# A graph-aggregation and two-expert feed-forward kernel: paced loads, 14 dense blocks, transposed bf16 one-hots, routing inside the branches

## The chip, the cores and the metric

The kernel runs on one core of one Trainium2 chip. The metric is the device time of one execution in microseconds (us). Three runs of the kernel before took 537.51, 539.44 and 539.79 us, median 539.44. The engines are TensorE (PE, with PEld for its weight loads), VectorE (DVE), ScalarE (ACT), GpSimd (POOL) and SyncE (SP); a "queue" is the order in which one engine issues its work.

## The reference

There are 3125 nodes with 256 features and 50000 edges, sorted by destination. Cut to what is computed:

```python
msgs = layernorm(x)[src] * edge_weight[:, None]
x = x + segment_sum(msgs, dst, 3125) @ gnn_weight
z = layernorm(x)                     # the input of the feed-forward part
logits = mean(z, axis=0) @ Wr + br   # one routing decision for all nodes
w = softmax(softmax(logits) * scale) # scale: capacity / expected load, at most 1
top_w, top_i = top 2 of w; top_w = softmax(top_w)
ffn = sum over the 2 experts e of top_w[e] * (gelu(z @ W1[e] + b1[e]) @ W2[e] + b2[e])
x = x + layernorm(ffn + z) * gamma + beta
```

## The kernel before

All matrices are kept as a rounded part and a rest ("high" and "low"), and a product is three matmuls: high by high, high by low, low by high. The nodes are cut into 25 blocks of 125. The work has four stages.

**Prologue.** `y = layernorm(x) @ gnn_weight` is made for the 25 blocks. SP loads x in five batches of 5 blocks, and each batch from the third on waits for the batch two before it. For each block b, TensorE transposes x (`turn_x`, L784, into ps_t or ps_d) and multiplies (`time_x`, L793, into one of three ps_adj buffers), ACT copies the transposed x (`keep_xt`, L572) and writes the high part of y (`high_y`, L578), DVE writes the low part (`low_y`, L1021). `time_x(b)` waits for `low_y(b - 3)`. SP stores y to a table in DRAM in six parts as they are ready (L379). Beside this the edges are found: DVE counts heads (L995) to get a row index h_idx; POOL gathers five groups of segments (`find_segments`, L484), ACT casts them (L586) and DVE counts in them (`count_segment`, L1028 to L1033); POOL gathers the edges (`find_edges`, L491), ACT casts them, TensorE turns them, and ACT and DVE place them (`keep_slots`, `floor_blocks`, `place_slots`). Two dictionaries named `among`, one for ACT and one for DVE, say after which block each of these steps stands. At the end DVE checks that every edge was found; the flag decides between the normal branch and a general one that is not taken here.

**Aggregation.** 13 blocks are "dense": for each, TensorE builds a 3125 x 125 adjacency out of one-hot products (`map_bank`, L829: 25 tiles in 7 banks, two instructions a tile) and multiplies it with all 25 blocks of y (`sum_dense`, L840: 75 matmuls of 256 columns). 12 blocks are "sparse": POOL gathers the rows of y from the table, 17 chunks of 128 edges a block (L510, one indirect DMA a chunk, a ring of 9 buffers), and TensorE multiplies each chunk with a window of weights (`sum_chunk`, L855: 3 matmuls). The stage is laid out in `steps = BANKS * (DENSE + 1)` = 98 steps; a step has one bank of maps, a seventh of a dense sum and its share of the 204 chunks (`chunks_by`, from step 4 on). Per bank DVE writes a bf16 one-hot (`lo_bf`, L1107) that ACT casts to f32 (`lo_hot`, L648), and the product `pair_hot` (L1112); after the maps ACT and DVE write the high and low adjacency (L657, L1122). Each finished block is added to x, normalised and turned (`make_x1`, `norm_z`, `turn_z` L867, `high_z` L678, `low_z` L1168) and stored.

**Routing.** After the branch DVE, ACT and TensorE compute the routing in a chain of small operations (from L1266). SP loads three spans of z and x back, then reads top_i and loads the experts' W1 in four parts (L438) and W2.

**Feed-forward.** 9 spans of 3 blocks; `block1` (L924), the gelu on ACT, the rest of it on DVE (L1314), `tile2` (L940), a normalisation and the store. The first span needs W1 split into high (ACT, L724) and low (DVE `low_w1`, L1255).

## Time and profile before

| | |
|---|---|
| median of 3 runs | 539.44 us |
| the profiled execution, its own time | 538.34 us |
| its span, first to last instruction | 536.5 us |
| mean granted TensorE clock | 0.957 of full speed |
| prologue | 0 to about 60 us |
| first gather of the aggregation | 65.72 us |
| aggregation | about 61 to 353 us |
| routing and the wait for W1 | about 353 to 378 us |
| feed-forward | about 378 to 536.5 us |

The profiled execution's time is 1.84 us above its span. Busy shares are averages over stages with different limits, so each stage is read by itself. Times in the rows are us from the start of the span unless marked ns.

### The profile page before, as it was taken

To read this page: it belongs to the slowest core of one execution; us is meant where nothing else is said; L and a number is where in the kernel's file an instruction comes from. 1 tells how busy PE (TensorE), PEld (TensorE's weight loads), DVE (VectorE), ACT (ScalarE), POOL (GpSimd) and SP (SyncE) were. 2 spreads that over 40 slices of the span, in tenths; PEclk is the share of its full clock that TensorE was granted. 3 is DMA by queue.
4 is the path that set the end of the run, shared out by engine and by line. 5 is a ranking of instruction groups with operands and counts; after the bars stand their busy time and mean duration, and the time that the engine had idled before them with its cause. 6 is when DMAs were issued, how large, how long until landed. Compare 5 with 4: busy or idle time off the path is not lost.

```text
span 536.5 us, 9819 instructions
## 1 busy us (share of the span) xinstructions
PE 464.5 (87%) x3501; PEld 446.7 (83%) x3501; DVE 410.9 (77%) x1065; ACT 246.3 (46%) x586; POOL 297.4 (55%) x260
## 2 busy tenths in 40 slices
PE   3776669899999999999999999831789999999993
PEld 2665668899989999999999999820789999999993
DVE  6676795868978989897888996224855789988975
ACT  1575443435354454454544452131584544544542
POOL 4530077777777777777777777600602235533432
PEclk9998799989999999999999999985699999999998
DMA  8954566787776878877777878839990011000112
GB/s 181 191 189 154 163 195 188 218 251 211 251 231 205 263 228 250 245 226 236 236 225 225 265 210 270 237 103 272 327 279 2 2 30 30 29 23 9 29 30 68
DMA packets 45270, 93.56 MB, mean 174 GB/s; under 512 B 6028, under 2 KB 27731, under 8 KB 45219
## 3 DMA queue, kind: packets, MB, share of 16 engines
q0 software_dynamic: 17296, 54.84, 34.9%
q1 hardware_dynamic: 27923, 38.07, 24.3%
q8 instruction: 29, 0.48, 0.4%
q14 instruction: 22, 0.18, 0.1%
HBM read 73.63 MB, written 19.25 MB: 173 GB/s over the span
## 4 chain that ended last, share of the span: by engine, by line
PE 67%; DVE 11%; DMA 9%; issue 4%; ACT 4%; POOL 3%; SPq 0%; DVEq 0%; POOLq 0%; ACTq 0%; PEldq 0%
PE ps_d L840 18%; PE ps_s L855 11%; PE ps_adj L829 11%; PE ps_adj L924 8%; PE ps_d L940 6%; PE ps_s L940 6%; DMA raw<-table,s_idx 4%; PE ps_t L924 3%; POOL raw L510 3%; DMA seg_i<-in_dst_dram,h_idx 2%; DMA w_raw<-in_L_ffn_W_dram 2%; PE ps_adj L793 1%; PE ps_t L867 1%; DVE w_l L1255 1%; DVE n_stats L1007 1%
## 5 line engine op out<-in xcount | busy, mean ns | idle before, releaser
L510 POOL DMA_INDIRECT raw<-table,s_idx x204 | 218.1, 1069 | 96.6 <-issue 80.0
L840 PE MATMUL ps_d<-y_rows,adj 125*125 125x256 f32 x975 | 137.3, 288 | 1.1 <-DVE adj L1122 1.1
L840 PEld LDWEIGHTS ps_d<-y_rows,adj 125*125 125x125 f32 x975 | 121.1, 187 | 1.7 <-DVE adj L1122 1.7
L855 PE MATMUL ps_s<-raw,win_wgt 128*125 128x256 f32 x612 | 92.6, 285 | 8.6 <-DMA raw<-table,s_idx 6.6
L829 PE MATMUL ps_adj<-pair_hot,lo_hot 128*125 128x125 f32 x650 | 89.3, 280 | 6.7 <-DVE pair_hot L1112 4.2
L855 PEld LDWEIGHTS ps_s<-raw,win_wgt 128*125 128x125 f32 x612 | 80.2, 187 | 12.1 <-DMA raw<-table,s_idx 8.0
L829 PEld LDWEIGHTS ps_adj<-pair_hot,lo_hot 128*125 128x125 f32 x650 | 82.0, 196 | 8.0 <-issue 6.0
L657 ACT CAST adj<-ps_adj 125x500 fp32r<-125x500 f32 (+1 forms) x91 | 52.9, 582 | 76.1 <-PE ps_adj L829 75.9
L648 ACT CAST lo_hot<-lo_bf 128x500 f32<-128x500 bf16 (+1 forms) x91 | 51.3, 564 | 47.3 <-DVE lo_bf L1107 46.9
L1122 DVE TENSOR_TENSOR adj<-ps_adj,adj 125x500 fp32r<-125x500 f32 (+1 forms) x91 | 56.2, 618 | 19.1 <-ACT adj L657 18.8
L1314 DVE TENSOR_TENSOR h_l<-h_x,h_h 128x378 fp32r<-128x378 f32 (+1 forms) x72 | 53.7, 748 | 19.0 <-ACT h_x L738 18.2
L1107 DVE TENSOR_TENSOR lo_bf<-iota_b,d_lo 128x500 bf16<-128x500 bf16 (+1 forms) x91 | 56.1, 617 | 0.4
L1112 DVE TENSOR_TENSOR pair_hot<-blk_hot,rel_wgt 128x500 f32<-128x500 bf16 (+1 forms) x91 | 56.1, 617 | 0.0
L924 PE MATMUL ps_adj<-zt,w_h 128*128 128x378 f32 (+1 forms) x216 | 47.3, 342 | 7.9 <-DVE w_l L1255 6.7
L735 ACT ACTIVATE h_h<-ps_adj,b_s 128x378 fp32r<-128x378 f32 (+1 forms) x54 | 30.1, 557 | 43.9 <-PE ps_adj L924 43.5
L528 POOL TENSOR_TENSOR res<-res,bias_b 125x768 f32<-125x768 f32 (+1 forms) x9 | 17.5, 1946 | 58.1 <-DVE bias_b L1309 32.1
L539 POOL TENSOR_TENSOR y_out<-w_raw,gb 125x768 f32<-125x768 f32 x7 | 12.9, 1842 | 61.6 <-DVE w_raw L1360 61.6
L924 PEld LDWEIGHTS ps_adj<-zt,w_h 128*128 128x128 f32 x216 | 38.2, 197 | 9.2 <-issue 8.4
L793 PE MATMUL ps_adj<-gw_mid,xt 128*125 128x256 f32 x100 | 29.4, 423 | 4.4 <-DVE y_rows L1021 1.6
L738 ACT ACTIVATE h_x<-ps_adj,b_s 128x378 f32<-128x378 f32 (+1 forms) x54 | 30.0, 555 | 6.3 <-DVE h_l L1314 5.9
L1168 DVE TENSOR_TENSOR z_ring<-ps_t,z_ring 128x252 fp32r<-128x252 f32 x25 | 10.5, 420 | 27.0 <-ACT z_ring L678 26.9
L924 PE MATMUL ps_adj<-zt,w_l 128*128 128x378 f32 (+1 forms) x108 | 27.8, 340 | 0.0
(218 smaller groups left out, 673.7 us busy)
## 6 DMA issues: line engine op xcount, KB each, us to landing
z_cols<-z_ring SPq DMA_DIRECT2D x25, 252.0 KB, 5.1
zt<-z_cols SPq DMA_DIRECT2D x8, 756.0 KB, 10.2
table<-y_rows SPq DMA_DIRECT2D x4, 1120.0 KB
raw<-table,s_idx POOLq DMA_INDIRECT x204, 4.2
x_ring<-in_x_dram SPq DMA_DIRECT2D x25, 125.0 KB
x_rows<-x_ring SPq DMA_DIRECT2D x25, 125.0 KB
x_in_sb<-in_x_dram SPq DMA_DIRECT2D x5, 560.0 KB
x_sb<-x_rows SPq DMA_DIRECT2D x8, 336.0 KB
```

What stands on the lines that cost most here:

```text
L510: pool.indirect_dma_start(out=raw[:, c % RING, :, :].rearrange("p h d -> p (h d)").bitcast(F32), out_offset=None, in_=table, in_offset=bas ...
L648: act.copy(lo_hot[:, u % 3, 0:n, :], lo_bf[:, u % 3, 0:n, :]).then_inc(lo_set, 1)
L657: act.copy(to.rearrange("p k (t d) -> p t k d", d=TILE), ps_adj[u % 3][0:BLK, 0:n * BLK].rearrange("p (t k d) -> p t k d", t=n, d=TILE)).t ...
L829: mm = pe.matmul(ps_adj[u % 3][0:BLK, t * BLK:t * BLK + BLK], lo_hot[:, u % 3, t, :], pair_hot[:, u % 3, t, :, :].rearrange("p k d -> p (k ...
L840: mm = pe.matmul(ps_d[i % 2][0:BLK, 0:dim], adj[0:BLK, i % 2, a, b, :], y_rows[0:BLK, b, y, :], start=(b == 0 and n == 0), stop=(b == bloc ...
L855: mm = pe.matmul(ps_s[g % 2][0:BLK, 0:dim], win_wgt[:, j, w, REACH:REACH + BLK], raw[:, c % RING, y, :], start=(j == 0 and n == 0), stop=( ...
L924: mm = pe.matmul(ps_hidden[m % 4][:, 0:PAD * (hi - lo)].rearrange("p (t n) -> p t n", n=PAD), wt[:, e, k, f * P:f * P + P], zt[:, lo:hi, z ...
L940: mm = pe.matmul(ps_sum[(SPAN_TILES * b + j) % 4][0:BLK, 0:dim], h[:, b, m, j * PAD:j * PAD + BLK], wt[:, m // FB, m % FB, :], start=(n == ...
L1107: dve.tensor_tensor(lo_bf[:, u % 3, 0:n, :], iota_b[:, :].unsqueeze(1).to_broadcast([P, n, BLK]), d_lo[:, at].unsqueeze(2).to_broadcast([P ...
L1112: dve.tensor_tensor(pair_hot[:, u % 3, 0:n, :, :], blk_hot[:, i % 2, own, :].unsqueeze(3).to_broadcast([P, n, blocks, TILE]), rel_wgt[:, i ...
L1122: dve.tensor_tensor(adj[0:BLK, i % 2, 1, :, at].rearrange("p k (t d) -> p t k d", d=TILE), ps_adj[u % 3][0:BLK, 0:n * BLK].rearrange("p (t ...
L1314: dve.tensor_tensor(h_l[:, b, m, 0:cols], h_x[:, m % 2, 0:cols], h_h[:, b, m, 0:cols].bitcast(F32), ALU.subtract).then_inc(h_low, 1)
```

## The change

- SP issues gw first, then two blocks of x with a semaphore of their own (`x_first`), then three; further batches of five wait for TensorE's transposes (`x_turned` 1, 5, 10, 15), and stores to the table stand between them.
- DVE's preparing casts stand ahead of the wait for the heads. h_idx is made for group 0 first. ACT's casts of heads and segments are gone: DVE compares the int32 data itself. Several roundings through f32 are gone, and the counting of placed edges is done once for all groups (`count_found`) and not per group. Both `among` dictionaries are new; `make_hots(0)` stands after block 16 and `make_hots(1)` after block 22.
- `DENSE = 14`: 14 dense and 11 sparse blocks, so 105 steps and 187 chunks.
- lo_bf, blk_hot, rel_hot and rel_wgt have the tile as their innermost index; two bf16 tables (lo_row, blk_row), copied by POOL, take the place of a broadcast row. lo_hot and pair_hot keep their layout.
- The routing is a function `route()` on PE, ACT and DVE that is called at the end of each branch, and `fetch_first` does so on SP, with fewer loads ahead of W1.

The core of the diff:

```diff
-DENSE = 13
+DENSE = 14
+X_FIRST = 2
-            lo_bf = sb1("lo_bf", [P, 3, BANK, BLK], BF16)
+            lo_bf = sb1("lo_bf", [P, 3, BLK, BANK], BF16)
-            blk_hot = sb1("blk_hot", [P, 2, TILES, blocks], BF16)
-            rel_hot = sb1("rel_hot", [P, TILES, TILE], BF16)
-            rel_wgt = sb1("rel_wgt", [P, 2, TILES, TILE])
+            blk_hot = sb1("blk_hot", [P, 2, blocks, TILES], BF16)
+            rel_hot = sb1("rel_hot", [P, TILE, TILES], BF16)
+            rel_wgt = sb1("rel_wgt", [P, 2, TILE, TILES])
...
+            load_rows(0, X_FIRST, x_first)
+            load_rows(X_FIRST, 5, x_in[0])
+            sp.wait_ge(x_turned, 1)
+            load_rows(5, 10, x_in[1])
+            sp.wait_ge(x_turned, 5)
+            load_rows(10, 15, x_in[2])
+            store_rows(0, 5)
+            sp.wait_ge(x_turned, 10)
+            load_rows(15, 20, x_in[3])
+            store_rows(5, 10)
+            sp.wait_ge(x_turned, 15)
+            load_rows(20, 25, x_in[4])
...
+            def fetch_first():
...
+                fetch_z(0)
+                fetch_x1(0)
+                fetch_x1(1)
+                sp.wait_ge(route_v, ROUTE_TOP)
...  (the four loads of W1, as before)
+                fetch_z(1)
...  (the two loads of W2)
             with sp.If(flag > 0):
                 pass_blocks([e[2] for e in ends])
+                fetch_first()
...
-                act.copy(lo_hot[:, u % 3, 0:n, :], lo_bf[:, u % 3, 0:n, :]).then_inc(lo_set, 1)
+                act.copy(lo_hot[:, u % 3, 0:n, :].rearrange("p t l -> p l t"), lo_bf[:, u % 3, :, 0:n]).then_inc(lo_set, 1)
...
-                dve.tensor_tensor(lo_bf[:, u % 3, 0:n, :], iota_b[:, :].unsqueeze(1).to_broadcast([P, n, BLK]),
-                                  d_lo[:, at].unsqueeze(2).to_broadcast([P, n, BLK]), ALU.is_equal).then_inc(lo_made, 1)
+                dve.tensor_tensor(lo_bf[:, u % 3, :, 0:n], lo_row[:, :, 0:n],
+                                  d_lo[:, at].unsqueeze(1).to_broadcast([P, BLK, n]), ALU.is_equal).then_inc(lo_made, 1)
...
                 dve.tensor_tensor(pair_hot[:, u % 3, 0:n, :, :],
-                                  blk_hot[:, i % 2, own, :].unsqueeze(3).to_broadcast([P, n, blocks, TILE]),
-                                  rel_wgt[:, i % 2, own, :].unsqueeze(2).to_broadcast([P, n, blocks, TILE]),
-                                  ALU.mult).then_inc(hot_made, 1)
+                                  blk_hot[:, i % 2, :, own].rearrange("p k t -> p t k").unsqueeze(3).to_broadcast(
+                                      [P, n, blocks, TILE]),
+                                  rel_wgt[:, i % 2, :, own].rearrange("p d t -> p t d").unsqueeze(2).to_broadcast(
+                                      [P, n, blocks, TILE]), ALU.mult).then_inc(hot_made, 1)
...
                     for q, b in ended(s - 1):
                         scale_z(q, b)
+                route()
             with dve.Else():
```

Three places where instructions move. First SP's queue at the start of the program; x_in_sb is the input x, gw_sb the graph weight, table the store of y. Before:

```order
L364 DMA heads_i<-in_heads_dram 128x200
L370 DMA x_in_sb<-in_x_dram 112x5x256
L370 DMA x_in_sb<-in_x_dram 13x5x256
L373 DMA gw_sb<-in_L_gnn_weight_dram 128x2x256
L370 DMA x_in_sb<-in_x_dram 112x5x256
L370 DMA x_in_sb<-in_x_dram 13x5x256
L370 DMA x_in_sb<-in_x_dram 112x5x256
```

Now, on the same queue:

```order
L378 DMA heads_i<-in_heads_dram 128x200
L379 DMA gw_sb<-in_L_gnn_weight_dram 128x2x256
L367 DMA x_in_sb<-in_x_dram 112x2x256
L367 DMA x_in_sb<-in_x_dram 13x2x256
L367 DMA x_in_sb<-in_x_dram 112x3x256
L367 DMA x_in_sb<-in_x_dram 13x3x256
L367 DMA x_in_sb<-in_x_dram 112x5x256
```

The weight stands ahead of x, and x begins with two blocks.

Second, DVE in the prologue, after the first block; seg_t and at_i are the counting in the segments, n_stats and n_mv the statistics of the second batch. Before:

```order
L1021 SCALAR_TENSOR_TENSOR y_rows<-ps_adj,n_rstd,y_rows 125x256
L1028 TENSOR_SCALAR seg_t,c_cnt<-seg_f,thr 125x250
L1032 TENSOR_TENSOR at_f<-c_cnt,off 125x1
L1033 CAST at_i<-at_f 125x1
L1021 SCALAR_TENSOR_TENSOR y_rows<-ps_adj,n_rstd,y_rows 125x256
L1028 TENSOR_SCALAR seg_t,c_cnt<-seg_f,thr 102x250
L1032 TENSOR_TENSOR at_f<-c_cnt,off 102x1
L1033 CAST at_i<-at_f 102x1
L1007 BN_STATS n_stats<-x_in_sb 125x6 x5
L1011 BN_AGGR n_mv<-n_stats 125x2 x5
L1021 SCALAR_TENSOR_TENSOR y_rows<-ps_adj,n_rstd,y_rows 125x256
```

Now:

```order
L1079 TENSOR_SCALAR seg_t,c_cnt<-seg_i,thr 125x250
L1083 TENSOR_TENSOR at_i<-c_cnt,off 125x1
L1072 SCALAR_TENSOR_TENSOR y_rows<-ps_adj,n_rstd,y_rows 125x256
L1079 TENSOR_SCALAR seg_t,c_cnt<-seg_i,thr 102x250
L1083 TENSOR_TENSOR at_i<-c_cnt,off 102x1
L1072 SCALAR_TENSOR_TENSOR y_rows<-ps_adj,n_rstd,y_rows 125x256
L1079 TENSOR_SCALAR seg_t,c_cnt<-seg_i,thr 125x250
L1083 TENSOR_TENSOR at_i<-c_cnt,off 125x1
L1072 SCALAR_TENSOR_TENSOR y_rows<-ps_adj,n_rstd,y_rows 125x256
L1058 BN_STATS n_stats<-x_in_sb 125x6 x5
L1062 BN_AGGR n_mv<-n_stats 125x2 x5
```

The first count moves ahead of the first block's low part, each count has one instruction less, and the second batch's statistics stand one block later.

Third, SP after the aggregation; zt and x_sb are the spans of z and x, w_raw the experts' weights. Before, outside the branch:

```order
L426 DMA zt<-z_cols 128x1512
L428 DMA x_sb<-x_rows 112x3x256
L428 DMA x_sb<-x_rows 13x3x256
L426 DMA zt<-z_cols 128x1512
L428 DMA x_sb<-x_rows 112x3x256
L428 DMA x_sb<-x_rows 13x3x256
L426 DMA zt<-z_cols 128x1512
L428 DMA x_sb<-x_rows 112x3x256
L428 DMA x_sb<-x_rows 13x3x256
L434 TENSOR_LOAD top_i
```

Now, inside the branch:

```order
L430 DMA x_sb<-x_rows 13x3x256
L430 DMA x_sb<-x_rows 112x3x256
L430 DMA x_sb<-x_rows 13x3x256
L442 TENSOR_LOAD top_i
```

and behind the loads of W1, with the end of the branch as the last row:

```order
L446 DMA w_raw<-in_L_ffn_W_dram 128x2x256
L424 DMA zt<-z_cols 128x1512
L450 DMA w_raw<-in_L_ffn_W_dram 128x4x256 x2
L455 UNCONDITIONAL_BRANCH
```

One span of z and two of x stand ahead of the read of top_i where three of each stood; the second span of z moves behind W1, and SP leaves the branch only after W2.

## Rows read from the trace of the kernel before

**Rows 1.** The page's first part: engine, busy us, share, instructions.
```profile
PE 464.5 (87%) x3501; PEld 446.7 (83%) x3501; DVE 410.9 (77%) x1065; ACT 246.3 (46%) x586; POOL 297.4 (55%) x260
```

**Rows 2.** Busy time by stretch: length, engines with instructions, granted clock, DMA share, GB/s.
```profile
15.00:60.00 45.00, 31.84 (x158) 24.71 (x156) 33.00 (x134) 27.32 (x80) 11.67 (x7) 0.96 0.62 170
60.00:110.00 50.00, 40.83 (x297) 38.52 (x298) 37.12 (x77) 19.57 (x42) 34.83 (x32) 0.91 0.69 201
110.00:330.00 220.00, 214.43 (x1825) 212.04 (x1825) 188.44 (x421) 104.54 (x264) 170.43 (x160) 1.00 0.79 237
330.00:353.00 23.00, 20.69 (x165) 19.47 (x163) 6.86 (x21) 4.09 (x15) 12.81 (x14) 1.00 0.73 219
353.00:378.00 25.00, 3.41 (x14) 1.66 (x14) 9.36 (x42) 7.50 (x25) 0.00 (x0) 0.59 0.71 210
```

**Rows 3.** Chain of waits, first 75 us: start, us, what.
```profile
7.91 8.56 DMA seg_i<-in_dst_dram,h_idx
...
59.47 0.41 DVE y_rows L1021
...
60.24 4.10 DMA table<-y_rows
```

**Rows 4.** Timeline of the prologue's start and the first gather; idle before in brackets.
```profile
11.55 0.66 DVE L1085 SCALAR_TENSOR_TENSOR gw_mid<-ps_d,gw_sb 128x512 f32<-128x512 f32 x1
12.27 0.92 PEld L793 LDWEIGHTS ps_adj<-gw_mid,xt 128*125 128x125 f32 x3 [2.09 <-DVE gw_mid L1085]
12.27 1.22 PE L793 MATMUL ps_adj<-gw_mid,xt 128*125 128x256 f32 x2 [1.37 <-DVE gw_mid L1085]
...
14.88 0.48 DVE L1021 SCALAR_TENSOR_TENSOR y_rows<-ps_adj,n_rstd,y_rows 125x256 fp32r<-125x256 f32 x1 [2.57 <-ACT y_rows L578]
...
65.72 0.98 POOL L510 DMA_INDIRECT raw<-table,s_idx  x1 [33.67 <-issue]
```

**Rows 5.** Timeline of TensorE in the middle of the aggregation.
```profile
156.63 1.66 PE L840 MATMUL ps_d<-y_rows,adj 125*125 125x256 f32 x12
158.12 0.87 PE L855 MATMUL ps_s<-raw,win_wgt 128*125 128x256 f32 x6
158.83 1.03 PE L829 MATMUL ps_adj<-pair_hot,lo_hot 128*125 128x125 f32 x8
159.63 0.60 PE L840 MATMUL ps_d<-y_rows,adj 125*125 125x256 f32 x3
```

**Rows 6.** Timeline of TensorE at the start of the aggregation.
```profile
61.17 6.59 PE L829 MATMUL ps_adj<-pair_hot,lo_hot 128*125 128x125 f32 x32 [4.21 <-DVE pair_hot L1112]
...
105.94 0.62 PE L855 MATMUL ps_s<-raw,win_wgt 128*125 128x256 f32 x3 [1.04 <-DMA raw<-table,s_idx]
108.28 1.00 PE L855 MATMUL ps_s<-raw,win_wgt 128*125 128x256 f32 x3 [1.72 <-DMA raw<-table,s_idx]
```

**Rows 7.** Waits from 110 to 330 us: total us, times, longest.
```profile
DVE z_ring L1168 <- ACT z_ring L678: 20.1, 16, 3.5
POOL raw L510 <- PE ps_s L855: 13.9, 42, 1.3
...
DVE adj L1122 <- ACT adj L657: 7.6, 12, 1.5
```

**Rows 8.** Groups by shape, busy us, mean ns; then two lines' minimum/median/maximum ns.
```profile
L1107 DVE TENSOR_TENSOR lo_bf<-iota_b,d_lo 128x500 bf16<-128x500 bf16 x78 | 52.5, 673 | 0.4
L1112 DVE TENSOR_TENSOR pair_hot<-blk_hot,rel_wgt 128x500 f32<-128x500 bf16 x78 | 52.4, 672 | 0.0
...
L1097 DVE TENSOR_TENSOR blk_hot<-iota_b,d_blk 128x625 bf16<-128x625 bf16 x13 | 10.5, 804 | 0.0
...
L593 ACT CAST e_f<-e_raw x5: 515/520/547, 28.8 to 41.2; 125x256 f32<-125x256 int32 x2, 102x256 f32<-102x256 int32 x2, 75x256 f32<-75x256 int32 x1
...
L586 ACT CAST seg_f<-seg_i x5: 395/400/409, 16.5 to 24.4; 125x250 f32<-125x250 int32 x2, 102x250 f32<-102x250 int32 x2, 75x250 f32<-75x250 int32 x1
```

**Rows 9.** Chain of waits from 353 to 384 us.
```profile
357.70 3.48 issue
...
368.35 8.61 DMA w_raw<-in_L_ffn_W_dram
...
378.69 5.17 DVE w_l L1255 x3
```

More of the change, by code:

```diff
@@ L1039, in place_slots @@
                     dve.wait_ge(wgt_kept, g + 1)
-                    rel = d_rel_f[:, 0:n]
-                    tick(dve.tensor_tensor(rel, d_raw[:, 1, at], tile_f[:, at], ALU.subtract))
-                    dve.tensor_copy(d_rel[:, at], rel)
-                    tick(dve.tensor_scalar(found_t[:, 0:n], rel, float(TILE), None, ALU.is_lt))
+                    dve.tensor_tensor(d_rel[:, at], d_raw[:, 1, at], tile_f[:, at], ALU.subtract)
+                    h = [h for h in range(NGR) if groups[h][0] == "dense"].index(g)
@@ L1063, in place_slots @@
-                dve.wait_ge(slots, g + 1)
-                if kind == "dense":
-                    h = [h for h in range(NGR) if groups[h][0] == "dense"].index(g)
-                    dve.wait_ge(floored, 3 * h + 3)
-                    dve.tensor_copy(d_blk[:, at], d_tmp[:, 2, 0:n])
-                    dve.scalar_tensor_tensor(out=d_lo[:, at], in0=d_tmp[:, 2, 0:n], scalar=-float(BLK),
-                                             in1=d_raw[:, 0, at], op0=ALU.mult, op1=ALU.add).then_inc(placed, 1)
```

446 lines of the change are left out of this document (232 added, 214 removed).

## The prediction

> **What bounds the kernel now.** I read the page's busy shares first, then the busy time by stretch, then the chain of waits at both ends of the aggregation, and last the timeline of TensorE in its middle. Over the whole span TensorE is busy for 87% and DVE for 77% [rows 1], but the stretches differ [rows 2]. From 15 to 60 us no engine is full: TensorE 31.8, DVE 33.0, ACT 27.3 of 45 us, and the DMA engines are at 0.62. This is a chain through three engines in which each holds up the others. From 110 to 330 us TensorE is busy for 214.4 of 220 us at full clock, and POOL waits for it for 13.9 us in all [rows 7], so the middle is TensorE's. From 60 to 110 us TensorE waits for gathers [rows 6], and from 353 to 378 us nothing big runs: it is the routing chain and the load of W1.
>
> The sum is made against the profiled execution: span 536.5 us, its own time 538.34 us, which is 1.1 us under the median of the three runs shown, 539.44.
>
> **The prologue.** The first low part of y starts at 14.88 us [rows 4], the last ends at 59.47 + 0.41 = 59.88 [rows 3]. So 24 blocks take 45.0 us, 1.87 a block. Two things change.
>
> The start. gw_mid ends at 12.2 us [rows 4] and the first products wait for it. Now gw is issued ahead of x and only two blocks of x are needed for the first transposes; DVE's casts run while the heads are in flight. What is then late is the statistics of all five first blocks, about as now, and the first count of segments, which stands ahead of the first low part and so waits for the first gather of segments. That gather takes 8.56 us from issue to landing [rows 3] while all of x is being loaded; with the later batches held back I take 4 to 6 us, and it is issued about 1.8 us earlier because one count stands ahead of it and not five. I take the first low part at 12.4 us: 2.5 us earlier, bounds 0 and 4.
>
> The pace. DVE's 33.0 us in the stretch lose about 3 us (one instruction less per count, the found-counts in one pass, the casts of d_rel and d_blk). If DVE were never held up, 30 us would be left; at today's ratio of busy to time (33.0 / 45.0 = 0.73) it would be 41 us. TensorE needs 31.8 us at its present clock, ACT loses five casts of 0.40 us [rows 8]. The data moved in the stretch are 170 GB/s by 45 us = 7.7 MB, which at the 237 GB/s of the middle [rows 2] take 32 us, so DMA is no shorter either. I take 37 us, nearer to the free run, since the steps on all three engines stand earlier than their data are late. That is 8 us less. Together the last low part comes 10.5 us earlier; bounds: 1 us (pace as now, minus DVE's work) and 17 us (30 + 2.5 + the make_hots that no longer stand among the last blocks).
>
> Behind it nothing changes: the last store lands 4.10 us after its issue [rows 3] and the first gather follows at 65.72 [rows 4]. The whole aggregation hangs on that gather, so I carry **-10.5 us** over in full. SP's loads of x now stand behind waits on TensorE, and behind those wait the stores of the table. A late batch would hold up TensorE, but each is released four blocks or more before its use, some 5 us.
>
> **14 dense blocks.** The 12 dense matmuls run from 156.63 to 158.12, 0.124 us each; six chunk matmuls 0.71 us, 0.118 each; eight map instructions 0.80 us, 0.10 each [rows 5]. A dense block costs 75 x 0.124 + 50 x 0.10 = 14.3 us, a sparse one 51 x 0.118 = 6.0 us. Swapping one gives **+8.3 us** on TensorE, in the stretch where TensorE is full. All of it is on the path.
>
> Back comes what TensorE loses to gathers. A step asks for 204 / 94 = 2.17 chunks now and 187 / 101 = 1.85 then. POOL's 160 gathers in 220 us are 1.375 us each with the waits; without the 13.9 us of waits for TensorE 1.29. So a step of gathers takes 2.8 us against TensorE's 3.00 (156.63 to 159.63) now, and 2.4 against 3.00 - 0.32 x 0.355 = 2.89 then. The ring fills early, and the waits at 104 to 109 us, 2.8 us plus a map at half speed behind them [rows 6], fall inside its lead. The first dense sum comes one chunk earlier, 1.3 us. At the end, from 330 to 353 us, TensorE is idle for 2.3 us [rows 2], part of it for gathers. I take **-4 us**, bounds -1 and -7.
>
> **The one-hots.** Two opposite effects on DVE. lo_bf (673 ns) and blk_hot (804 ns) [rows 8] now have all three operands in bf16 with neighbours in a row. No row shows such an operation faster, so lo_bf lies between 673 ns and, halving all but the smallest overhead, about 350; I take 400. pair_hot (672 ns) now reads its f32 weight at steps of 25 words where it read runs of five. The nearest row is ACT's cast of edge data at steps of three words: 520 ns for 256 elements against 400 for 250 in a row [rows 8], so 0.46 ns more per element, 0.23 us for 500: 0.90 us. The far row is w_l, three operations of 512 elements in 5.17 us beside POOL's additions [rows 9]: 1.72 us. I take 1.1. On ACT the write of lo_hot takes the same step; ACT is busy for 104.5 of 220 us and hides even a doubling.
>
> Is DVE the bound then? From 110 to 330 us it waits for 27.7 us [rows 7], so it is taken for 192 us in 73 steps: 2.62 us a step. Less 0.27 for lo_bf and 0.05 for blk_hot is 2.30; TensorE's step is 2.89. So 0.59 us is spare, and pair_hot may reach about 1.3 us before DVE sets the pace. At 1.1 us DVE is 92% taken against 87% now, and steps with a window on top will make TensorE wait a little: **+1.5 us**, bounds -3 (DVE lighter, 5.6 us of TensorE's idle time shrink) and +35 (pair_hot at 1.72 us: 0.42 over the spare time, times the 84 full banks of 14 blocks).
>
> The Trainium skill, "VectorE: DVE Perf Modes" (Mode 2x_1P), says that tensor_tensor yields two results a cycle when every operand is 16-bit and adjacent; no row before shows one. By that lo_bf would be near 0.4 us. The skill's "Vector Engine (DVE) Microarchitecture Reference" (Measured stream behaviour on trn2) speaks against the change: a port runs at full rate only on pairs of adjacent 4-byte words; one source hopping at every element measured 1.73 ns per column against 1.05, and small steps of 24 words on both sources or on the output 2.50. As estimates pair_hot would be 1.0 or 1.4 us by it, and the sum would be 1 us lower or about 7 us higher. The row on e_f agrees in direction.
>
> **The routing.** At 357.70 the chain has 3.48 us of issue [rows 9], in which DVE goes from the branch to the first routing operation and has nothing to wait for. With the routing inside the branch this goes: -3.1 us. W1 lands 8.61 us after its issue, behind three spans of z and x (128 x 1512 and 125 x 768 words each, 3.5 MB in all). Now 1.5 MB stand ahead of it. At the 237 GB/s of the middle [rows 2] 2.0 MB less are 8 us, but a load does not land in less than some 4 us (the table's store took 4.10 [rows 3], and W1 is 1 MB), so I take 3 us off its flight. SP issues it 3 us earlier. W1 would be there 6 us earlier. But the jump out of the branch is now taken behind low_w1(0): 3 us in which DVE does not start low_w1(1 to 3), which are on the chain with 5.17 us [rows 9]. They are slow because POOL adds beside them, and part of POOL's additions now fall into the jump. TensorE's and ACT's jumps lie beside the load. I take **-5 us**, bounds -2 and -8. Past it the feed-forward is unchanged.
>
> **Sum.** 538.34 - 10.5 + 8.3 - 4 + 1.5 - 5 = 528.6, so 529 us.
>
> The Trainium skill, "Runtime: NRT & Kernel Launch" (Instruction fetch mechanics), has it that a taken branch outside the current pages costs a fetch before execution goes on. The 3.48 us agree; by that rule alone the fetch is moved and not removed, and the sum would be 2 to 3 us higher if nothing on DVE hid it.
>
> **The rivals.**
> - *DVE becomes the bound.* The place is pair_hot in every step, the price 0.1 us of it above 1.3 us costs 84 x 0.1 = 8.4 us, decided from 1.3 us on. At 1.45 us: 529 - 1.5 + 12.6, and 3 for the gaps at the steps with a window, = 543 us, slower than before. For it: DVE is the second busiest engine, 188 of 220 us [rows 2], and the far row. Against: the near row. 17%.
> - *The prologue does not shorten.* The chain is held by latencies between the engines and not by order or loads; with 1 to 3 us in place of 10.5 the time is 537 us. For it: the idle parts are spread over all three engines. Against: DMA waits and counts stood in the chain. 13%.
> - *All engines run free.* The prologue ends at its busy time, 17 us earlier, the ramp gives 6 and DVE gets lighter: 538.34 - 17 + 8.3 - 6 - 2 - 6 = 516 us; a milder case is 520. 18%.
> - My forecast, with its own range 522 to 535: 52%.
>
> **Chances.** About 0.5% (2.7 us) is what a measurement of this kernel can tell from no change. My forecast and the free run are faster; of the slow prologue some 4 in 13 stay within 0.5%, and of the DVE case some 4 in 17. Faster 0.78, same 0.09, slower 0.13. Range 516 to 542.
>
> **What would show it.** In the profile after: the last low part near 49 us and the first gather near 55; the middle with TensorE at 97% and steps of 2.9 us; pair_hot between 0.9 and 1.3 us and lo_bf near 0.4; no wait for gathers after the first two dense blocks; no issue time ahead of the first routing operation, but some 3 us of it on DVE before low_w1(1). It is wrong if DVE is busy without gaps and TensorE waits for pair_hot or adj in the middle, or if the first gather is later than 62 us.

## The result, and the profile after

The changed kernel takes 535.29 us, median of 7 runs (533.74 to 536.43); the kernel before took 539.44 on the same chip (7 runs, 537.51 to 540.94). The ratio is 0.992, 95% interval 0.990 to 0.994: faster by 0.8%, some 4 us, where I forecast 10. The direction was right; the size was not, and neither were most of its terms. 535.3 lies just outside the 522 to 535 of my own forecast, and inside the whole range of 516 to 542.

The profiled execution has a span of 533.5 us against 536.5. Three events cut it into four stretches: POOL's first gather, the last turn of z on TensorE (the end of the aggregation), and the first `tile2`, where the feed-forward has got going. The same cut serves for all kernels below; the last column is the span less the third event. Each row is one profiled execution. Six kernels (after, and a, b, d, f and g below) have the same prologue but for the one-hots' layout and number; their first gathers start at 62.1 to 64.7 us, and their last low parts of y at 56.6 to 58.3, so a difference of 1 or 2 us in the first column can be the execution and not the edit.

| kernel | first gather | to last turn of z | to first tile2 | to the end |
|---|---|---|---|---|
| before | 65.72 | 290.8 | 38.7 | 141.3 |
| after | 62.75 | 294.8 | 35.6 | 140.3 |
| difference | -3.0 | +4.0 | -3.1 | -1.0 |

The page's first part, after:

```profile
PE 470.3 (88%) x3575; PEld 454.3 (85%) x3575; DVE 434.2 (81%) x1062; ACT 290.1 (54%) x595; POOL 301.6 (57%) x246
```

Busy time by stretch, with the columns of [rows 2]:

```profile
15.00:60.00 45.00, 31.07 (x152) 24.40 (x153) 29.54 (x106) 25.12 (x69) 10.09 (x6) 0.92 0.70 202
60.00:110.00 50.00, 42.80 (x334) 41.29 (x333) 44.39 (x84) 29.74 (x49) 38.11 (x31) 0.93 0.64 181
110.00:330.00 220.00, 213.98 (x1826) 211.58 (x1825) 207.70 (x426) 136.42 (x267) 171.14 (x145) 1.00 0.73 218
330.00:353.00 23.00, 22.70 (x192) 22.36 (x191) 9.35 (x25) 5.78 (x17) 12.83 (x13) 1.00 0.70 214
353.00:378.00 25.00, 8.06 (x31) 5.62 (x29) 10.88 (x46) 10.89 (x31) 4.21 (x3) 0.60 0.68 205
```

From 15 to 60 us DVE's work fell from 33.0 to 29.5 us, and yet the stretch is not shorter: the DMA engines went from 0.62 to 0.70 busy, and TensorE's clock fell from 0.96 to 0.92. In the middle DVE went up from 188.4 to 207.7 us, ACT from 104.5 to 136.4, while TensorE is as full as it was.

The prologue in the chain of waits and in DVE's line of low parts (minimum/median/maximum ns, first and last start), answering to [rows 3] and [rows 4]:

```profile
9.27 6.30 DMA seg_i<-in_dst_dram,h_idx
...
58.16 3.20 DMA table<-y_rows
...
62.75 5.65 DMA raw<-table,s_idx
```
```profile
L1072 DVE SCALAR_TENSOR_TENSOR y_rows<-ps_adj,n_rstd,y_rows x25: 450/483/484, 12.1 to 57.3; 125x256 fp32r<-125x256 f32 x25
```

The first low part starts 2.8 us earlier, at 12.1 for 14.88. The transfer of 6.30 us in the chain is the third group's, issued at 9.27. The first group's is issued at 5.89 us (7.91 before), and its count waits for nothing when DVE comes to it, behind the statistics (timeline of DVE):

```profile
11.20 0.19 DVE L1068 RECIPROCAL n_rstd<-n_dev 125x5 f32<-125x5 f32 x1 [0.37 <-ACT n_dev L598]
11.31 0.43 DVE L1079 TENSOR_SCALAR_CACHE_REDUCE seg_t<-seg_i,thr 125x250 f32<-125x250 int32 x1
```

The last low part starts at 57.3, so from the first start to the last 24 blocks take 45.2 us; before it was 44.5, with the last start at 59.4. The table's last store lands after 3.20 us for 4.10 [rows 3]: -2.8 + 0.7 - 0.9 makes the 3.0 of the first gather. This is where TensorE stands the longest (timeline of TensorE and DVE; [idle before <- what ended it]):

```profile
42.96 1.17 DVE L1151 TENSOR_TENSOR pair_hot<-blk_hot,rel_wgt 128x500 f32<-128x500 bf16 x1
...
44.05 0.48 DVE L1072 SCALAR_TENSOR_TENSOR y_rows<-ps_adj,n_rstd,y_rows 125x256 fp32r<-125x256 f32 x1
...
44.79 1.72 DVE L1058 BATCH_NORM_STATS2 n_stats<-x_in_sb 125x6 f32<-125x256 f32 x5
46.54 0.45 DVE L1062 BATCH_NORM_AGGREGATE n_mv<-n_stats 125x2 f32<-125x6 f32 x5
...
50.25 0.15 DVE L1119 TENSOR_REDUCE found_sum<-found 128x1 f32<-128x2 f32 x1
...
50.55 0.19 PE L852 MATMUL ps_d<-ones,found_sum 128*1 128x1 f32 x2 [4.56 <-DVE found_sum L1119]
50.67 1.99 PE L826 MATMUL ps_adj<-gw_mid,xt 128*125 128x256 f32 x4
```

DVE has make_hots(0) (pair_hot is its last piece), a placing, five statistics and the found count in one pile. TensorE has nothing to do for 4.6 us until found_sum (2.92 us at the same place before), and its next four matmuls take 1.99 us, where they take 1.03 at full clock. The window of these two microseconds has a granted clock of 0.54, near the lower of its two levels (1.2 of 2.4 GHz):

```profile
50.60:52.60 2.00, 2.00 (x7) 1.49 (x7) 0.20 (x1) 0.00 (x0) 0.00 (x0) 0.54 1.01 330
```

TensorE also waits three times for the cast edges e_f, 4.8 us in all; the longest of these stops stands ahead of a stretch (36.5 to 40.9 us) with a granted clock of 0.61. Before it was 4.2 us in five waits.

```profile
36.54 0.39 PE L805 MATMUL ps_s<-ident,e_f 100*128 100x100 f32 x2 [2.43 <-ACT e_f L619]
```

In the middle, the waits that answer to [rows 7], and the groups by shape that answer to [rows 8]:

```profile
POOL raw L543 <- PE ps_s L889: 14.4, 31, 1.2
...
DVE z_ring L1208 <- ACT z_ring L704: 6.5, 10, 1.1
...
PE ps_d L874 <- DVE adj L1162: 3.6, 4, 1.2
```
```profile
L543 POOL DMA_INDIRECT raw<-table,s_idx x145 | 173.2, 1195 | 49.2 <-issue 34.7 <-PE ps_s L889 14.4
...
L1151 DVE TENSOR_TENSOR pair_hot<-blk_hot,rel_wgt 128x500 f32<-128x500 bf16 x65 | 78.1, 1201 | 0.0
L674 ACT CAST lo_hot<-lo_bf 128x500 f32<-128x500 bf16 x65 | 72.3, 1112 | 35.2 <-DVE lo_bf L1146 34.9
...
L1146 DVE TENSOR_TENSOR lo_bf<-lo_row,d_lo 128x500 bf16<-128x500 bf16 x65 | 31.0, 476 | 0.4
```

lo_bf fell to 476 ns as hoped, pair_hot rose to 1201. What I had not looked at is the first row: a gather's issue on POOL takes 1195 ns in the mean, and 1073 in the same view of before.

The routing, from the chain of waits:

```profile
359.42 3.79 DMA z_cols<-z_ring
...
369.07 5.04 DMA w_raw<-in_L_ffn_W_dram
...
374.76 4.73 issue
379.48 2.00 DVE w_l L1239
```

The issue time ahead of the first routing operation is gone, as forecast, but SP now waits for the store of z_cols (3.79 us), and the jump out of the branch is 4.73 us on the chain where I had 3. The three w_l behind it take 3.19 us where they took 5.17.

### The profile page after: what moved, and what is told of

Its sections match the earlier page's. It is cut to its first block, busy times and chain, and to the rows that moved or that the text cites. A ratio compares the mean times of both kernels' runs of the same rounds, so it can differ in the third digit from the quotient of the medians.

```text
span 533.5 us, 9961 instructions
## 1 busy us (share of the span) xinstructions
PE 470.3 (88%) x3575; PEld 454.3 (85%) x3575; DVE 434.2 (81%) x1062; ACT 290.1 (54%) x595; POOL 301.6 (57%) x246
## 4 chain that ended last, share of the span: by engine, by line
PE 60%; DVE 21%; ACT 6%; DMA 5%; issue 5%; POOL 1%; SPq 1%; DVEq 0%; POOLq 0%; ACTq 0%
PE ps_d L874 15%; PE ps_adj L961 9%; PE ps_s L889 8%; PE ps_adj L863 8%; PE ps_d L977 6%; PE ps_s L977 6%; DVE pair_hot L1151 5%; PE ps_t L961 3%; DVE adj L1162 2%; DVE lo_bf L1146 2%; PE ps_adj L826 2%; DMA raw<-table,s_idx 2%; DVE win_wgt L1183 1%; POOL raw L543 1%; DVE n_stats L1058 1%
## 5 line engine op out<-in xcount | busy, mean ns | idle before, releaser
L874 PE MATMUL ps_d<-y_rows,adj 125*125 125x256 f32 x1050 | 147.8, 288 | 3.6 <-DVE adj L1162 3.6
L874 PEld LDWEIGHTS ps_d<-y_rows,adj 125*125 125x125 f32 x1050 | 130.1, 186 | 4.5 <-DVE adj L1162 4.4
L674 ACT CAST lo_hot<-lo_bf 128x500 f32<-128x500 bf16 (+1 forms) x98 | 97.2, 994 | 47.0 <-DVE lo_bf L1146 46.6
L1151 DVE TENSOR_TENSOR pair_hot<-blk_hot,rel_wgt 128x500 f32<-128x500 bf16 (+1 forms) x98 | 106.3, 1084 | 0.0
L863 PE MATMUL ps_adj<-pair_hot,lo_hot 128*125 128x125 f32 x700 | 94.1, 275 | 7.1 <-ACT lo_hot L674 5.9
L889 PE MATMUL ps_s<-raw,win_wgt 128*125 128x256 f32 x561 | 86.7, 287 | 3.9 <-DMA raw<-table,s_idx 2.4
L683 ACT CAST adj<-ps_adj 125x500 fp32r<-125x500 f32 (+1 forms) x98 | 57.8, 590 | 46.1 <-PE ps_adj L863 45.8
L889 PEld LDWEIGHTS ps_s<-raw,win_wgt 128*125 128x125 f32 x561 | 75.3, 190 | 5.4 <-issue 3.6
L1146 DVE TENSOR_TENSOR lo_bf<-lo_row,d_lo 128x500 bf16<-128x500 bf16 (+1 forms) x98 | 45.9, 469 | 1.4 <-issue 0.9
L1232 DVE TENSOR_SCALAR res<-x_sb,z_rstd,z_shift 125x256 f32<-125x256 f32 x25 | 22.9, 969 | 4.8 <-DMA x_sb<-x_rows 4.5
```

Of the source, the lines that this page charges most:

```text
L674: act.copy(lo_hot[:, u % 3, 0:n, :].rearrange("p t l -> p l t"), lo_bf[:, u % 3, :, 0:n]).then_inc(lo_set, 1)
L683: act.copy(to.rearrange("p k (t d) -> p t k d", d=TILE), ps_adj[u % 3][0:BLK, 0:n * BLK].rearrange("p (t k d) -> p t k d", t=n, d=TILE)).t ...
L863: mm = pe.matmul(ps_adj[u % 3][0:BLK, t * BLK:t * BLK + BLK], lo_hot[:, u % 3, t, :], pair_hot[:, u % 3, t, :, :].rearrange("p k d -> p (k ...
L874: mm = pe.matmul(ps_d[i % 2][0:BLK, 0:dim], adj[0:BLK, i % 2, a, b, :], y_rows[0:BLK, b, y, :], start=(b == 0 and n == 0), stop=(b == bloc ...
L889: mm = pe.matmul(ps_s[g % 2][0:BLK, 0:dim], win_wgt[:, j, w, REACH:REACH + BLK], raw[:, c % RING, y, :], start=(j == 0 and n == 0), stop=( ...
L1146: dve.tensor_tensor(lo_bf[:, u % 3, :, 0:n], lo_row[:, :, 0:n], d_lo[:, at].unsqueeze(1).to_broadcast([P, BLK, n]), ALU.is_equal).then_inc ...
```

## The experiments

Two theories of mine stood at the start. **A**: the prologue's pace is set by the order in which the three engines take their work, and not by loads or busy time. **B**: the 14th dense block eats most of the gain, since TensorE is the bound in the middle. The rivals to A are the transfers; to B, that DVE's slower pair_hot does.

All times are medians of 4 runs (10 for i); the ratio is to the kernel before on the same chip. The last three columns are those of the table above, from one profiled execution each.

| kernel | us | ratio, 95% interval | first gather | to last turn | to tile2 |
|---|---|---|---|---|---|
| a: 13 dense | 547.3 | 1.015 (1.008 to 1.021) | 63.8 | 306.7 | 34.9 |
| b: weights in runs | 530.1 | 0.982 (0.976 to 0.988) | 62.8 | 290.5 | 36.1 |
| d: routing outside | 532.9 | 0.988 (0.982 to 0.994) | 63.0 | 295.0 | 32.8 |
| f: a and b | 526.2 | 0.977 (0.973 to 0.981) | 62.1 | 286.0 | 35.2 |
| g: b and d | 528.4 | 0.980 (0.976 to 0.984) | 64.7 | 288.8 | 33.2 |
| h: late check | 532.4 | 0.989 (0.985 to 0.993) | 58.5 | 296.0 | 35.6 |
| i: loads unpaced | 539.2 | 1.001 (0.999 to 1.003) | 66.1 | 295.5 | 35.9 |
| j: a, b, d, h | 519.8 | 0.965 (0.962 to 0.968) | 57.9 | 286.4 | 32.9 |
| k: j, statistics spread | 524.3 | 0.976 (0.972 to 0.980) | 61.7 | 285.3 | 33.1 |
| l: j, old lo_bf | 524.5 | 0.976 (0.972 to 0.980) | 60.2 | 289.0 | 33.1 |
| n: j, edges later | 518.1 | 0.962 (0.956 to 0.968) | 56.1 | 285.6 | 33.0 |

**a: 13 dense blocks.** `-DENSE = 14` `+DENSE = 13`.

> The changed kernel with 13 dense blocks (12 sparse) as before, all else as changed. Theory (my sum): the 14th dense block costs TensorE 14.3 - 6.0 = 8.3 us and brings back about 4 us of gather waits, of which most was already hidden; so about 4 us less than the changed kernel's 535.3: 531, and the middle of the stage still full of TensorE work. Rival (gathers bound with 13): POOL's gathers and the ring hold TensorE up again, the stage keeps its length, 534 to 537.

547.32 us, 12 us slower than with 14. The block does not eat the gain here, so theory B falls; the rival (gathers bound, 534 to 537) has the right mechanism and was too mild. The chain of waits from 110 to 330 us, summed by line, for a and then for after:

```profile
by line: POOL raw L543 17.7%; DMA raw<-table,s_idx 17.0%; PE ps_d L874 16.2%; PE ps_s L889 10.1%; PE ps_adj L863 9.8%; issue 7.1%; DVE pair_hot L1151 5.8%; DVE adj L1162 2.9%; DVE lo_bf L1146 2.4%; DVE win_wgt L1183 2.1%; ACT lo_hot L674 1.
```
```profile
by line: PE ps_d L874 26.1%; PE ps_adj L863 16.0%; PE ps_s L889 14.0%; DVE pair_hot L1151 10.7%; DVE adj L1162 5.4%; issue 5.3%; DVE lo_bf L1146 4.6%; DVE win_wgt L1183 3.3%; ACT lo_hot L674 2.3%; DVE win_hot L1171 2.0%; ACT z_ring L704 1.9
```

With 13 blocks a third of the chain is POOL's issues and their flight. POOL's mean issue is 1165 ns in this stretch (176.0 us in 151), with 0.30 us between two: 204 x 1.465 = 299 us, and the gathers took 296 (63.8 to 359.8). So the changed kernel could not have kept 13 dense blocks.

**b: the weights of pair_hot in runs of five.**

```diff
-            rel_wgt = sb1("rel_wgt", [P, 2, TILE, TILES])
+            rel_wgt = sb1("rel_wgt", [P, 2, TILES, TILE])
...
-                    dve.tensor_tensor(rel_wgt[:, i % 2, :, :], rel_hot[:, :, :],
+                    dve.tensor_tensor(rel_wgt[:, i % 2, :, :].rearrange("p t d -> p d t"), rel_hot[:, :, :],
...
-                                  rel_wgt[:, i % 2, :, own].rearrange("p d t -> p t d").unsqueeze(2).to_broadcast(
+                                  rel_wgt[:, i % 2, own, :].unsqueeze(2).to_broadcast(
```

> The changed kernel with rel_wgt alone back in the layout with runs of five neighbours (it is written through a turned view, 125 elements a block). pair_hot took 1199 ns in the changed kernel and 672 before. Theory (the f32 operand's step of 25 words costs it): pair_hot back to 650 to 750 ns; the time falls by 1 to 2 us, since TensorE waited for DVE only a few us in the middle: about 534. Rival (the bf16 operand blk_hot, now at steps of 25, costs it): pair_hot stays over 1.0 us and the time at 535.3. A third: DVE is what the stage waits for, then 530 or less.

530.06 us, more than the theory gave, and at the edge of the third case on record, that the stage waits for DVE. The same groups, of b:

```profile
L543 POOL DMA_INDIRECT raw<-table,s_idx x144 | 149.2, 1036 | 72.3 <-PE ps_s L889 46.5 <-issue 25.7
...
L1151 DVE TENSOR_TENSOR pair_hot<-blk_hot,rel_wgt 128x500 f32<-128x500 bf16 x66 | 44.4, 672 | 0.0
```

pair_hot is back at 672 ns although blk_hot still steps by 25, so only the f32 operand's step costs. TensorE's waits for DVE's adj in the stage fall from 3.6 us in all to 1.3. And POOL's issue is 1036 ns for 1195: DVE's operation lengthens it. The timeline of after shows the longest such pair, POOL beside pair_hot:

```profile
163.07 1.21 DVE L1151 TENSOR_TENSOR pair_hot<-blk_hot,rel_wgt 128x500 f32<-128x500 bf16 x1
163.10 2.01 POOL L543 DMA_INDIRECT raw<-table,s_idx  x1 [0.30 <-issue]
...
165.41 0.95 POOL L543 DMA_INDIRECT raw<-table,s_idx  x1 [0.30 <-issue]
...
165.66 0.54 DVE L1146 TENSOR_TENSOR lo_bf<-lo_row,d_lo 128x500 bf16<-128x500 bf16 x1
```

The issue that starts with pair_hot takes 2.01 us, the one without it 0.95. Over all 145 issues of after between 110 and 330 us, the 50 that share no time with a pair_hot take 0.99 us in the mean (0.94 to 1.29), the 51 that share 0.6 us or more with one 1.50.

The Trainium skill, "SBUF — State Buffer" (Who interferes with whom), says that VectorE and GpSimd contend only for one shared pair of ports, under an exclusive lock, and that a VectorE instruction with two inputs in SBUF contends with a GpSimd instruction that reads SBUF. The trace agrees for pair_hot. It does not show such a price for every operation of this kind: the issue at 165.41 runs across a whole lo_bf, which has two inputs in SBUF as well, in 0.95 us. The same section infers that descriptor generation is not what such an operation holds up; here it is the indirect issues that get longer, and which part of an issue waits, no run shows.

**f: 13 dense blocks and the runs.** Both edits.

> 13 dense blocks as before, with rel_wgt in runs of five (pair_hot 672 ns). With 13 dense and pair_hot at 1.2 us the stage was as long as POOL's gathers: 204 of 1.154 + 0.30 us = 297 us against 296 measured. Theory (the stepping pair_hot lengthens POOL's indirect issues, and only that made 13 dense slow): the mean gather falls to about 1.04 us, 204 x 1.34 = 273 us, TensorE sets the pace again, the stage is 280 to 284 us and the time 524 to 527, below the 530 of the same kernel with 14 dense. Rival (with 13 dense the other changes, or the latency of the gathers, keep it bound): 535 or more.

526.16 us: the theory, with a stage of 286.0 us where it had 280 to 284. With a light pair_hot 13 dense blocks are faster than 14 (0.977 against 0.982 of the kernel before, with intervals that overlap; 4.5 us in the stage, 286.0 and 290.5, and over all kernels of the table with a light pair_hot and the new lo_bf 285.3 to 286.4 for 13, 288.8 and 290.5 for 14), with the heavy one slower by 12. The chain by line is TensorE's again:

```profile
by line: PE ps_d L874 40.2%; PE ps_s L889 25.1%; PE ps_adj L863 23.5%; issue 2.8%; PE ps_t L901 2.2%; DVE win_wgt L1183 1.1%; ACT z_ring L704 1.1%; DVE lo_bf L1146 0.8%; DVE win_hot L1171 0.7%; DVE adj L1162 0.7%; DVE pair_hot L1151 0.6%; D
```

**l: lo_bf back in the old layout,** on top of j. The table lo_row goes back with it, and ACT's cast of lo_bf writes in a row again (609 ns).

```diff
-                dve.tensor_tensor(lo_bf[:, u % 3, :, 0:n], lo_row[:, :, 0:n],
-                                  d_lo[:, at].unsqueeze(1).to_broadcast([P, BLK, n]), ALU.is_equal)
+                dve.tensor_tensor(lo_bf[:, u % 3, 0:n, :], lo_row[:, 0:n, :],
+                                  d_lo[:, at].unsqueeze(2).to_broadcast([P, n, BLK]), ALU.is_equal)
```

> The four edits, with lo_bf and its row back in the old layout (DVE 673 ns and ACT 609 ns a bank, in place of 473 and 1108). Theory (neither engine sets the pace of the middle, but the first maps wait for ACT's lo_hot): TensorE waits about 2 us less at the first maps, DVE is busy for 0.2 us a bank more at no cost: 0 to 2 us less than with the four edits alone. Rival (the lighter DVE is what shortens the waits, so the new layout carries part of the gain): 2 to 5 us more.

524.45 us, 4.7 more than j: the rival. The stage is 2.6 us longer and the prologue 2.3. POOL's mean issue in the middle is 1068 ns with the old lo_bf and 1032 with the new. The shorter lo_bf leaves POOL more room; that this is the whole cause of the stage's 2.6 us is argued. The prologue's share wasn't followed up.

**d: routing behind the branch.** The calls of `route()` on PE, ACT and DVE and of `fetch_first()` on SP stand once, after the branch, with the new order of loads.

```diff
-                route()
             with dve.Else():
...
-                route()
+            route()
```

> The changed kernel with the routing, and SP's loads for it, behind the branch again, with the new short order of the loads ahead of W1. Theory (the jump is moved and not removed; what the stage won came from the shorter order of loads): about 3 us of issue come back ahead of col_sum, and the 5.9 us of issue ahead of low_w1(1) go: within 1 us of the changed kernel, 535 to 536. Rival (the place in the branch brings the gain, as my sum had it): 538 to 539.

532.89 us, and better than either expected: 2.4 us less than the changed kernel, where the theory had them within 1 us. The chain of d, where the last fence of the section above has after's:

```profile
359.12 3.55 issue
...
368.86 3.67 DMA w_raw<-in_L_ffn_W_dram
...
374.26 5.17 DVE w_l L1236 x3
```

From the last turn of z to the first tile2 it takes 32.8 us, and 35.6 with the routing inside. The same step shows in the six kernels of the table with the routing outside (32.8 to 33.2) and in six with it inside (34.9 to 36.1). So the shorter order of loads ahead of W1 brought 5.9 us (38.7 to 32.8), and the move into the branch took 2.8 back. Counted from the last turn of z, W1 is at ACT after 14.6 us in d and after 14.3 in after: 0.3 us earlier for all the moving, since SP has to wait for the store of z_cols first. And then the jump stands between the W1 rests on DVE. It is longer there: in DVE's timeline it is 5.91 us of issue time, where d has 3.19 ahead of the routing, and it falls while W1, W2 and the spans are in flight. That the transfers make it longer is argued.

**g: b and d together.** 

> rel_wgt in runs of five and the routing behind the branch again, 14 dense blocks. Each edit alone gave 530.1 and 532.9 against about 535 of the changed kernel. If they lie in different stages and add up: 527 to 528. If the gain of one was noise or both hang on one wait: 530.

528.40 us, and both stages show their gain; the first gather came 1.9 us later in the profiled run, for no edit of it, which is the scatter named above.

**e: the bare loop.** All edge work but the first count behind the loop over blocks, on all three engines; 25 blocks remain with their statistics and loads.

> The changed kernel with all work on the edges but the first count (casts, turns, counts, placing, the found check, the first two banks of one-hots) behind the loop over the 25 blocks on PE, ACT and DVE. The whole gets longer by 10 to 25 us; what counts is the loop by itself, from the first low part to the last, 45 us now. Theory (the order of the edge work between the blocks holds the loop up): the loop takes 27 to 32 us, 1.1 to 1.3 a block, with one short stop a batch for the statistics. Rival (loads of x and the transfer beside them, or the chain of latencies through the three engines, set the pace): it stays above 38 us, and the waits are for x_in or for y_rows and xt in every block.

```profile
L1071 DVE SCALAR_TENSOR_TENSOR y_rows<-ps_adj,n_rstd,y_rows x25: 452/484/485, 12.0 to 46.7; 125x256 fp32r<-125x256 f32 x25
```
```profile
32.90 0.48 DVE L1071 SCALAR_TENSOR_TENSOR y_rows<-ps_adj,n_rstd,y_rows 125x256 fp32r<-125x256 f32 x1 [0.28 <-ACT y_rows L611]
37.52 0.48 DVE L1071 SCALAR_TENSOR_TENSOR y_rows<-ps_adj,n_rstd,y_rows 125x256 fp32r<-125x256 f32 x1 [4.14 <-ACT y_rows L611]
```

The loop takes 34.7 us, 6.5 a batch where it runs free, and stops once for 4.1 us. The stop is TensorE's: it waits 2.10 us for the load of b1, which stands behind x in SP's queue, and its next four matmuls take 2.07 us, with a granted clock of 0.50 from 34.9 to 37.0 us. 34.7 us lies between the theory (27 to 32) and the rival (above 38). The edge work costs the loop 10 us; how much of that is its order and how much the work itself this run doesn't separate, since both are gone. 547.21 us (one run) is the price of doing the edges afterwards.

**h: the found check late.**

```diff
-                if b == 20:
+                if b == 23:
                     pe.wait_ge(b1_kept, 1)
                     pe.wait_ge(found_all, 1)
...
-                     15: [place_slots(3)], 16: [make_hots(0)], 17: [place_slots(4), stat_batch(4)],
-                     19: [scale_batch(4), count_found], 21: [set_flag], 22: [make_hots(1)]}
+                     15: [place_slots(3)], 17: [place_slots(4), stat_batch(4)], 19: [scale_batch(4)],
+                     20: [count_found], 22: [make_hots(0)], 24: [set_flag, make_hots(1)]}
```

> The changed kernel with the order at the prologue's end altered: make_hots(0) from after block 16 to after 22, the found-count from 19 to 20, TensorE's matmul of it from block 20 to 23, the flag to after block 24. Theory (DVE's pile of make_hots(0), placing, statistics and count ahead of block 20 stops TensorE for 2.9 and 4.6 us and puts it at half clock): the last low part ends 3 to 5 us earlier, at 53 to 55 us, the first gather at 58 to 60, the time 531 to 533. Rival (the same work only moves to later blocks, and the first maps wait for it): last low part at 57 as now or the gain is lost at the first maps, 535.

532.44 us; the last low part starts at 53.2 for 57.3, and the first gather at 58.47 for 62.75. Both are inside what the theory gave. The 2.9 us in the expectation are no stop of the changed kernel's TensorE; 2.92 us is what the kernel before waits for found_sum. The stage behind is 1.2 us longer, so 3 us are left in all.

**i: the loads of x unpaced.**

```diff
-            sp.wait_ge(x_turned, 1)
             load_rows(5, 10, x_in[1])
-            sp.wait_ge(x_turned, 5)
             load_rows(10, 15, x_in[2])
```

and so on, with the table's stores behind all loads.

> The changed kernel with all loads of x issued at the start, no wait for TensorE between them, the stores of the table behind them. Theory (loads don't set the pace of the loop, the order of the work does): the prologue's end moves by less than 1 us; the segment gathers take up to 2 us more, as before. 535 to 537. Rival (the paced loads come too late, above all the last batch, which stopped the bare loop for 4.1 us): the last low part 2 us or more earlier, 533 or less.

539.21 us, 4 more: neither. The chain's first transfer of segments, and the first count, which waits for the gather that POOL issued at 5.89 us:

```profile
9.27 9.97 DMA seg_i<-in_dst_dram,h_idx
...
16.77 0.47 DVE L1073 TENSOR_SCALAR_CACHE_REDUCE seg_t<-seg_i,thr 125x250 f32<-125x250 int32 x1 [5.11 <-DMA seg_i<-in_dst_dram,h_idx]
```

9.97 us in place of 6.30, and 5.11 us of waiting where the changed kernel has none. The first low part comes at 17.4 us, 5.3 later, and the loop is 2.2 us shorter, 43.0. So the pacing is worth its place through the segment gather beside the loads, and costs a little pace.

**k: statistics spread.** j, with one tile's `bn_stats` after each block for batches 2 to 4, the aggregate one block ahead of ACT's root as before (the text below says two), x released at the 3rd, 7th and 12th turn, and the edge order of n.

> The four edits and, in the prologue, what the waits point to: one tile's statistics after each block in place of five at once for batches 2 to 4, the aggregate two blocks ahead of ACT's root, TensorE's turns of the edges one or two blocks later, x released two or three blocks earlier. ACT waits for n_mv 6.3 us and TensorE for e_f 4.8 us in the loop now. Theory (order sets the loop): the last low part 3 to 5 us earlier than with the four edits alone, the time 3 to 5 us lower. Rival (the loop is at what the three engines can do in turn): within 1 us of it.

524.25 us, 4.5 more than j. A miss, and the timeline says why:

```profile
32.45 0.43 DVE L1226 BATCH_NORM_STATS2 n_stats<-x_in_sb 125x6 f32<-125x256 f32 x1 [6.75 <-DMA x_in_sb<-in_x_dram]
```

DVE now reaches the statistics of batch 3 before its load has landed. It waits for x for 10.0 us in 2, and ACT and TensorE stand for 6.0 and 6.1 us behind the first of them.

**o and p: the stores of the table's first 15 blocks moved behind the others,** in k and in j. These two take the transfers out of the loop and pay for them afterwards.

> k_spread_order with the stores of the table's first 15 blocks moved behind the others, so that the loads of x don't share the DMA engines and SP's queue with them; the first gather gets later by the 3.7 MB. Only the loop counts. In k DVE waited for x twice, 6.8 and 3.2 us. If the transfers set the loop's pace: both waits go and the last low part comes at 43 to 47 us in place of 56.9. If the order alone does: waits for x stay, over 52 us.

> j_four_edits with the same stores moved behind the others. Its loop ended at 53.2 us. If the order of the three engines' work sets the loop and the transfers are hidden in it: 52 to 53.5. If the transfers do: 49 or less.

DVE's low parts in k, o, j and p:

```profile
L1069 DVE SCALAR_TENSOR_TENSOR y_rows<-ps_adj,n_rstd,y_rows x25: 450/478/484, 12.3 to 56.5; 125x256 fp32r<-125x256 f32 x25
```
```profile
L1067 DVE SCALAR_TENSOR_TENSOR y_rows<-ps_adj,n_rstd,y_rows x25: 450/478/485, 12.2 to 48.7; 125x256 fp32r<-125x256 f32 x25
```
```profile
L1069 DVE SCALAR_TENSOR_TENSOR y_rows<-ps_adj,n_rstd,y_rows x25: 451/482/485, 12.3 to 52.7; 125x256 fp32r<-125x256 f32 x25
```
```profile
L1067 DVE SCALAR_TENSOR_TENSOR y_rows<-ps_adj,n_rstd,y_rows x25: 450/483/485, 12.2 to 52.8; 125x256 fp32r<-125x256 f32 x25
```

In j nothing moves (52.7 and 52.8): the transfers are hidden and the order sets the pace. In k 7.8 us go (56.5 to 48.7, where 43 to 47 was expected): with k's order the transfers set it, by the shared DMA engines or by the place of the loads in SP's queue, which these runs don't separate. 24 blocks in 36.5 us, the pace that I forecast, is there only when both are out of the way. (527.44 and 534.49 us in all, one run each.)

**j and n: the edits together.** j has 13 dense blocks, the runs, the routing outside and the late check; n moves the edge work in the prologue besides:

```diff
-            edges_after = {7: 0, 9: 1, 11: 2, 12: 3, 14: 4}
+            edges_after = {7: 0, 10: 1, 12: 2, 14: 3, 16: 4}
```

with ACT's casts, keeps and floors and DVE's placing one or two blocks later.

> The four edits that each helped, together: rel_wgt in runs, 13 dense blocks, routing behind the branch, the found check late. f (the first two) gave 526.2; the routing behind the branch was worth about 2 us, the late check about 3. If they add up: 520 to 522. If the 13 dense blocks leave the stage bound by gathers, an earlier prologue still moves everything forward, so the rival is only that one edit was noise: 524.

> The four edits with the edge work alone in the later order (TensorE's turns after blocks 7, 10, 12, 14, 16; ACT's casts, keeps and floors and DVE's placing moved with them), loads and statistics as in j_four_edits (519.8; last low part ends at 53.2). TensorE waits 4.8 us for e_f there. Theory (in-order waits for the edge work still cost the loop 3 us or more): last low part at 50 to 51, time 516 to 518. Rival (the loop is held by the transfers of x and the table, so a wait removed here comes back as one for x or for another engine): within 1 us of 519.8.

519.80 and 518.06 us: the four edits add up, and n's last low part starts at 50.8. n's gain over j is 1.9 us in the loop, and the 4.8 us for which j's TensorE waits for e_f are gone; the runs' ranges overlap (518.2 to 520.1 and 516.4 to 521.1), so it is seen in one trace each and not in the time. n is 3.8% faster than the kernel before and 3% faster than the changed one. Theory A holds for the changed kernel's order (h, n and p), and gives way to the transfers once the order is better (k and o).

## Why the prediction was wrong

**The start of the prologue: right.** 2.5 us earlier forecast, 2.8 measured. The first segment gather takes at most 5.4 us (5.89 to 11.31; I took 4 to 6), and i shows that it is the pacing that makes it so.

**The pace: the step that failed.** I scaled DVE's lighter work to 41 us and went on to 37, "since the steps on all three engines stand earlier than their data are late". Counted as there, to the end of the last low part, the loop is 45.7 us (57.3 + 0.48 - 12.1) for 45.0 before: the 8 us never came. I had counted busy times and not followed the new order: from 41.6 to 50.4 us DVE has a pile ahead of the found check, with three low parts among it, and TensorE stands for 4.6 us behind it, where it stood for 2.9 before, and for 4.8 us in three waits at e_f, where it was 4.2. h and n give back 4.1 and 1.9 us by order alone. I also took the stretch's 7.7 MB for granted, but the pacing moves loads into it: 202 GB/s by 45 us are 9.1 MB, and k and o show that the transfers are the next bound.

So it is my rival "the prologue does not shorten", at 13%, that came true in its number (1 to 3 us in place of 10.5). Its mechanism did not: it had latencies between the engines and not order or loads, and order gives most of it back. The sign that I had named for a wrong forecast, a first gather later than 62 us, is there (62.75).

**"Behind it nothing changes": right.** The 3.0 us of the first gather are the prologue's gain, carried over in full; by the scatter of the six like prologues it is 1.1 to 3.7.

**The 14th dense block, +8.3 - 4: right as a price, wrong as a judgement.** The net +4.3 is close to what f and b measure (286.0 and 290.5 in the stage). But it holds only with a light pair_hot. I priced pair_hot on DVE alone and kept 1.29 us for a gather; POOL's issue grew to 1.20 + 0.30, and with 13 blocks that is the bound (a). In the change as it stands the block saves 12 us.

**The one-hots, +1.5.** lo_bf was 476 ns for 400 taken, pair_hot 1201 for 1100, inside the 1.3 us from which I had DVE as the bound. Yet b shows that pair_hot costs 4.3 us of the stage (294.8 to 290.5). The threshold was worked out from a mean step; in the chain of after the five largest DVE rows hold 26% of the middle, in that of f under 4%. The rival "DVE becomes the bound" was right in mechanism and wrong in size: it shows below the 1.3 us from which I had it. lo_bf brought more than I gave it (l).

**The stage as a whole: near, by luck.** Forecast +8.3 - 4 + 1.5 = +5.8, measured +4.0. The steps are 290.8 (before), 286.0 (f, all but the block and the heavy pair_hot), 290.5 (b, with the block), 294.8 (after): -4.8, +4.5 and +4.3, one profiled execution each. The middle one is my +8.3 - 4; for the two others together I had +1.5, and they come to -0.5 only because they cancel.

**The routing, -5: inside its bounds, with wrong terms.** Measured -3.1, with bounds of -2 and -8. The shorter order of loads alone gives -5.9, the move into the branch +2.8, where I had the move as the larger gain. The Trainium skill, "Runtime: NRT & Kernel Launch" (Instruction fetch mechanics), by which a taken branch costs a fetch wherever it stands, had made my sum 2 to 3 us higher, so -2 to -3 here; the measured -3.1 is nearer to that than to -5. The traces show issue time and not what fills it.

**The sum of what was measured**: -3.0 in front, +4.0 in the stage, -3.1 at the routing, -1.0 behind it, which makes the -3.0 of the spans (with roundings -3.1). Forecast were -10.5, +5.8, -5 and 0: of the 6.6 us between the two sums the prologue alone has 7.5, and the others nearly cancel. The -1.0 behind the first tile2 has no experiment; all kernels here have 140.3 to 141.0 in that column for 141.3 before.
